# Attention pipeline: constants, rotation tables, gates and row moments moved to other slots and beats

**Profiler page.** One profiled execution on the slowest core, in us unless ns is written; L12 is line 12 of the kernel. 1 busy time (PEld: TensorE's weight loads), 2 busy tenths in 40 slices (PEclk: granted clock), 3 DMA queues, 4 the chain that ended last, 5 costly groups with the idle time before them and its releaser, 6 DMA issues.

```text
span 1705.6 us, 23707 instructions
## 1 busy us (share of the span) xinstructions
PE 1555.4 (91%) x8656; PEld 1111.5 (65%) x8656; DVE 849.6 (50%) x2372; ACT 487.8 (29%) x941; POOL 614.4 (36%) x1394
## 2 busy tenths in 40 slices
PE   4769999999999998989999999989999999999895
PEld 4547777777777776765558877545555565587773
DVE  3776778777877775545861111134444454311110
ACT  4654343433434332211002222123132200021221
POOL 1055656555655565530133434200010101333343
PEclk9778999999999997889999999999899999999998
DMA  8110011000101002114317998420000104388782
GB/s 271 39 33 20 21 21 23 20 19 20 24 22 24 20 20 87 52 61 154 124 31 229 299 281 270 108 95 7 19 25 25 44 7 166 111 278 280 225 260 55
DMA packets 132100, 165.91 MB, mean 97 GB/s; under 512 B 56870, under 2 KB 59430, under 8 KB 131728
## 3 DMA queue, kind: packets, MB, share of 16 engines
q1 hardware_dynamic: 111504, 144.30, 25.8%
q0 software_dynamic: 14336, 9.80, 3.2%
q10 hardware_dynamic: 6144, 10.29, 1.7%
HBM read 149.33 MB, written 38.80 MB: 110 GB/s over the span
## 4 chain that ended last, share of the span: by engine, by line
PE 46%; DMA 23%; DVE 14%; issue 7%; POOL 5%; ACT 5%; SPq 1%; POOLq 0%; ACTq 0%; DVEq 0%
DMA out_dram<-OB,slot 10%; PE PS L1364 10%; DMA moe_out<-OB,slot 9%; PE PS L1372 5%; PE PS L471 5%; PE PS L637 4%; PE PS L610 3%; DVE cacc L893 2%; POOL ut L1187 2%; POOL uu L1189 2%; ACT OB L1525 2%; DMA uu<-in_unit_dram 2%; PE PS L588 1%; PE PS L551 1%; DVE V L1001 1%
## 5 line engine op out<-in xcount | busy, mean ns | idle before, releaser
L1454 PE MATMUL PS<-BT,W 128*128 128x128 f32 x2048 | 244.2, 279 | 1.6 <-ACT BT L1513 1.5
L1454 PEld LDWEIGHTS PS<-BT,W 128*128 128x128 f32 x2048 | 238.3, 195 | 3.9 <-ACT BT L1513 3.0
L471 PE MATMUL PS<-XB,W 128*128 128x256 f32 x768 | 201.2, 416 | 31.3 <-ACT GT L719 9.5
L471 PEld LDWEIGHTS PS<-XB,W 128*128 128x128 f32 x768 | 154.7, 209 | 59.7 <-ACT eC L713 10.2
L1742 DVE SCALAR_TENSOR_TENSOR eth<-eth,PS 128x256 f32<-128x256 f32 x64 | 27.0, 422 | 333.5 <-ACT eth L1519 333.5
L1187 POOL TENSOR_TENSOR ut<-uu,nn 96x60 f32<-96x60 f32 (+24 forms) x496 | 148.9, 300 | 113.3 <-DMA uu<-in_unit_dram 78.8
L1364 PE MATMUL PS<-XNT,SW 128*128 128x512 f32 x384 | 171.9, 599 | 4.2 <-ACT OB L1525 4.2
L1189 POOL TENSOR_TENSOR uu<-uu,ut 96x60 f32<-96x60 f32 (+24 forms) x496 | 153.7, 310 | 38.9
L893 DVE SCALAR_TENSOR_TENSOR cacc<-raw,CW,cacc 128x256 f32<-128x256 f32 x288 | 121.1, 487 | 23.0 <-ACT cacc L702 16.6
L1364 PEld LDWEIGHTS PS<-XNT,SW 128*128 128x128 f32 x384 | 71.7, 192 | 86.7 <-issue 80.8
L1464 PE MATMUL PS<-W,hT 128*128 128x512 f32 x256 | 120.1, 593 | 0.0
(11 more groups left out here) (285 smaller groups left out, 2600.2 us busy)
## 6 DMA issues: line engine op xcount, KB each, us to landing
W<-in_w_dram SPq DMA_DIRECT2D x64, 1024.0 KB, 6.4
W<-in_w_dram SPq DMA_DIRECT2D x64, 512.0 KB, 7.4
nn<-blocks SPq DMA_DIRECT2D x16, 384.0 KB
moe_in<-XN SPq DMA_DIRECT2D x17, 256.0 KB, 2.3
X<-in_x_dram SPq DMA_DIRECT2D x4, 1024.0 KB, 12.3
moe_out<-X SPq DMA_DIRECT2D x16, 256.0 KB, 2.7
X<-moe_out SPq DMA_DIRECT2D x4, 1024.0 KB, 9.2
out_dram<-X SPq DMA_DIRECT2D x16, 256.0 KB, 2.0
```

The costliest lines, as they stand in the source:

```text
L471: ins = e.matmul(PS[:, PBANK[p], v * TB:v * TB + TB], W[:, k, ct * 128:ct * 128 + 128], XB[:, B % 3, k, :], start=k == 0, stop=k == 3)
L1454: ins = e.matmul(PS[:, bank, f * 128:f * 128 + 128], W13[:, y % NW, k, f * 128:f * 128 + 128], BT[:, x % 2, k, :], start=k == 0, stop=k == 3)
```

**Starting point.**

- median of 3 runs: 1703.02 us (1695.93 to 1707.34)
- profiled execution: 1707.7 us, span 1705.6 us
- granted TensorE clock, mean: 0.953
- busy share of the span, TensorE / VectorE / ScalarE / GpSimd: 91% / 50% / 29% / 36%
- 0 to 140 us: TensorE busy: 89.2 us of 140
- 140 to 580 us: TensorE busy: 421.1 us of 440
- 140 to 580 us: VectorE busy: 339.0 us of 440

**Reference program.**

```python
q, k, v = (silu(causal_conv4(norm(x) @ W.T)) for W in (Wq, Wk, Wv))   # 6 heads, 64 / 64 / 128 wide
g = -exp(A_log) * softplus(norm(x) @ Wa.T + dt_bias)
beta = sigmoid(norm(x) @ Wb.T)
for t in range(T):
    S = S * exp(g[t])
    S = S + k[t] * ((v[t] - k[t] @ S) * beta[t])
    o[t] = q[t] @ S
x = x + (rmsnorm(o * silu(norm(x) @ Wg.T)) * norm_w) @ Wo.T
x = x + mixture(layernorm(x))
x = x + recurrence(layernorm(x))     # mag, theta from nu_log, theta_log; the rotation tables hold cos and sin of t * theta
x = x + mixture(layernorm(x))
```

**Modification.**

- The first load of X takes two tiles instead of four; the other two come behind the first third of the weights.
- The constants move from slot 0 to slots 3 and 4. Each quarter of the tables is spread over four slots (4 to 16 in all), with its three VectorE pieces in beat 13 and its two sines in beat 11, in buffers of its own.
- The end of the gates (beta, g) moves from beat 14 of slot 2B to beat 1 of slot 2B+1; G, T, ss and what follows them move to later beats.
- The moments of the rows of X that an output slot has finished move from its beat 15 to beat 1 of the next slot, and three late transposes by two beats.
- GpSimd's first fills come behind its first power.

```diff
-TURNS = {(17 + n // 4, (8 + 2 * n) if n < 4 else 1 + 2 * (n % 4)): n for n in range(NT - 1)}
+CONST_SLOT, ROT_SLOTS = 3, (4, 7, 10, 13)
+TURNS = {(17 + n // 4, (8 + 2 * n) if n < 4 else (3 if n > 11 else 1) + 2 * (n % 4)): n for n in range(NT - 1)}
...
+        rs = sb("rs", [128, 3, 512], c=att)
+        tf, A1, A2 = rs[:, 0, :], rs[:, 1, :], rs[:, 2, :]
...
         def sp_attention(e, w):
             e.dma_start(CON[:, :], a["consts"]).then_inc(d_con, 16)
-            e.dma_start(X[:, 0:4, :], xv[:, 0:4, :]).then_inc(d_x[0], 16)
+            e.dma_start(X[:, 0:2, :], xv[:, 0:2, :]).then_inc(d_x[4], 16)
             e.dma_start(SM[:, :], a["small"]).then_inc(d_sm, 16)
             e.dma_start(WAB[:, :, :], a["wab"].rearrange("(c p) n -> p c n", p=128)).then_inc(d_wab, 16)
             e.dma_start(CW[:, :, :], a["convw"].rearrange("(c p) n -> p c n", p=128)).then_inc(d_cw, 16)
-            w.wait_ge(d_x[0], 16)
+            w.wait_ge(d_x[4], 16)
             for j in range(3):
                 e.dma_start(W[:, :, 768 * j:768 * j + 768] if j < 2 else Wg[:, :, :], wv[:, :, 768 * j:768 * j + 768]).then_inc(d_w[j], 16)
                 w.wait_ge(d_w[j], 16)
+                if j == 0:
+                    e.dma_start(X[:, 2:4, :], xv[:, 2:4, :]).then_inc(d_x[0], 16)
             e.dma_start(WO[:, :, :], a["wo"].rearrange("(c p) n -> p c n", p=128)).then_inc(d_wo, 16)
             for i in range(1, 4):
...
         def pe_attention(e, w):
...
             def proj(B, half, b):
...
-                if half == 0 and b == 4:
+                if half == 0 and b == 9:
                     w.wait_ge(*G_INI.at("ones", 0))
                     w.wait_ge(*V_XN.at("g", B))
                     w.wait_ge(*bank7[0])
...
-                if half == 0 and b == 11:
+                if half == 0 and b == 12:
                     w.wait_ge(*V_INI.at("unit", 0))
                     w.wait_ge(*V_GG.at("g2", B))
                     w.wait_ge(*bank7[0])
...
-                if half == 1 and b == 4:
+                if half == 1 and b == 9:
                     w.wait_ge(*A_NRM.at("sq", B))
                     w.wait_ge(*bank7[0])
...
         def act_attention(e, w):
...
-                    if B == 2:
-                        w.wait_ge(*A_ROT.at("s0", 3))
...
-                if half == 0 and b == 5:
+                if half == 0 and b == 10:
                     Cp = PS[:, 7, 16:28].rearrange("p (i h) -> p i h", h=H)
...
-                if half == 0 and b == 12:
+                if half == 0 and b == 13:
                     w.wait_ge(*P_GG.at("T", B))
...
-                if half == 1 and b == 1:
+                if half == 1 and b == 5:
                     w.wait_ge(*V_PROJ.at("act", 6 * B + 2))
...
-                if half == 1 and b == 6:
+                if half == 1 and b == 11:
                     w.wait_ge(*V_NRM.at("ss", B))
...
             def tables(s, b):
...
-                if s == 0 and b == 0:
+                if s == CONST_SLOT and b == 9:
...
-                if s == 0 and b == 1:
+                if s == CONST_SLOT and b == 13:
...
-                if s == 0 and b == 2:
+                if s == CONST_SLOT + 1 and b == 1:
...
-                n = s
-                tf, A1 = XB[:, 2, :, :].rearrange("p k n -> p (k n)")[:, 0:512], XB[:, 2, :, :].rearrange("p k n -> p (k n)")[:, 512:1024]
-                if n < 4 and b == 3:
-                    w.wait_ge(*V_ROT.at("b", n - 1))
-                    e.dma_start(tf, a["tidx"][:, 512 * n:512 * n + 512]).then_inc(*d_ti.did("in", n))
-                if n < 4 and b in (11, 13):
-                    j = (13 - b) // 2
-                    dst = (gs, o)[j][:, 0:4, :].rearrange("p h n -> p (h n)")
-                    w.wait_ge(*V_ROT.at("w3" if j else "w5", n))
-                    w.wait_ge(*d_tb[j].at("out", n - 1))
-
-                    e.activation(dst, A1, ACT.Sin, scale=TWO_PI).then_inc(*A_ROT.did(f"s{j}", n))
-                    w.wait_ge(*A_ROT.at(f"s{j}", n))
-                    e.dma_start(tabs[j, :, 512 * n:512 * n + 512], dst).then_inc(*d_tb[j].did("out", n))
+                for n in range(4):
+                    part = (s - ROT_SLOTS[n], b)
+                    if part == (0, 3):
+                        w.wait_ge(*V_ROT.at("b", n - 1))
+                        w.wait_ge(*d_tb[1].at("out", n - 1))
+                        e.dma_start(tf, a["tidx"][:, 512 * n:512 * n + 512]).then_inc(*d_ti.did("in", n))
+                    if part in ((2, 11), (3, 11)):
+                        j = 3 - part[0]
+                        dst = (A2, tf)[j]
+                        w.wait_ge(*V_ROT.at("w3" if j else "w5", n))
+                        w.wait_ge(*d_tb[j].at("out", n - 1))
+
+                        e.activation(dst, A1, ACT.Sin, scale=TWO_PI).then_inc(*A_ROT.did(f"s{j}", n))
+                        w.wait_ge(*A_ROT.at(f"s{j}", n))
+                        e.dma_start(tabs[j, :, 512 * n:512 * n + 512], dst).then_inc(*d_tb[j].did("out", n))
...
         def dve_attention(e, w):
...
-                if b == 14:
+                if half == 0 and b == 1:
                     z2 = za[:, tt, :]
                     w.wait_ge(*A_XN.at("be", B))
                     e.tensor_scalar(beta[:, tt, :], beta[:, tt, :], 1.0, None, ALU.add).then_inc(*V_XN.did("b1", B))
...
                     e.scalar_tensor_tensor(g[:, tt, :], sp[:, tt, :], -1.0, ea[:, :].unsqueeze(1).to_broadcast([128, 2, H]), ALU.mult, ALU.mult).then_inc(*V_XN.did("g", B))
-                if half == 0 and b == 5:
+                if half == 0 and b == 10:
                     Gp = PS[:, 7, 0:12].rearrange("p (i h) -> p i h", h=H)
...
-                if half == 0 and b == 6:
+                if half == 0 and b == 11:
                     w.wait_ge(*A_GG.at("eG", B))
...
-                if half == 1 and b == 5:
+                if half == 1 and b == 10:
                     w.wait_ge(*P_NRM.at("ss", B))
...
-                if half == 1 and b == 7:
+                if half == 1 and b == 12:
                     w.wait_ge(*A_NRM.at("rn", B))
...
-                if b == 15:
-                    w.wait_ge(*V_OUT.at("x", ch))
-                    e.bn_stats(bst[:, ch, :], X[:, ch, :]).then_inc(*V_OUT.did("st", ch))
-                    w.wait_ge(*V_OUT.at("st", ch))
-                    e.bn_aggr(bmv[:, ch, :], bst[:, ch, :]).then_inc(*V_OUT.did("ag", ch))
+                if b == 15 and ch == NT - 1:
+                    moments(ch)
+
+            def moments(ch):
+                w.wait_ge(*V_OUT.at("x", ch))
+                e.bn_stats(bst[:, ch, :], X[:, ch, :]).then_inc(*V_ST.did("st", ch))
+                w.wait_ge(*V_ST.at("st", ch))
+                e.bn_aggr(bmv[:, ch, :], bst[:, ch, :]).then_inc(*V_ST.did("ag", ch))
...
             def tables(s, b):
...
-                if n < 4 and b == 9:
-                    w.wait_ge(*d_ti.at("in", n))
-                    w.wait_ge(*V_TAB.at("u", 0))
-                    w.wait_ge(*A_ROT.at("s0", n - 1))
-                    e.tensor_scalar(A1, tf, col(5), None, ALU.mult).then_inc(*V_ROT.did("a", n))
-                    w.wait_ge(*V_ROT.at("a", n))
-                    wrap("w0", "w1", n)
-                    e.scalar_tensor_tensor(A1, tf, col(6), A1, ALU.mult, ALU.add).then_inc(*V_ROT.did("b", n))
-                    w.wait_ge(*V_ROT.at("b", n))
-                    wrap("w2", "w3", n)
-                if n < 4 and b == 12:
-                    w.wait_ge(*A_ROT.at("s1", n))
-                    e.tensor_scalar(A1, A1, 0.25, None, ALU.add).then_inc(*V_ROT.did("c", n))
-                    w.wait_ge(*V_ROT.at("c", n))
-                    wrap("w4", "w5", n)
+                for n in range(4):
+                    part = (s - ROT_SLOTS[n], b)
+                    if part == (0, 13):
+                        w.wait_ge(*d_ti.at("in", n))
+                        w.wait_ge(*V_TAB.at("u", 0))
+                        w.wait_ge(*A_ROT.at("s0", n - 1))
+                        w.wait_ge(*d_tb[0].at("out", n - 1))
+                        e.tensor_scalar(A1, tf, col(5), None, ALU.mult).then_inc(*V_ROT.did("a", n))
+                        w.wait_ge(*V_ROT.at("a", n))
+                        wrap("w0", "w1", n)
+                    if part == (1, 13):
+                        e.scalar_tensor_tensor(A1, tf, col(6), A1, ALU.mult, ALU.add).then_inc(*V_ROT.did("b", n))
+                        w.wait_ge(*V_ROT.at("b", n))
+                        wrap("w2", "w3", n)
+                    if part == (2, 13):
+                        w.wait_ge(*A_ROT.at("s1", n))
+                        e.tensor_scalar(A1, A1, 0.25, None, ALU.add).then_inc(*V_ROT.did("c", n))
+                        w.wait_ge(*V_ROT.at("c", n))
+                        wrap("w4", "w5", n)
...
             def tail(s, b):
+                if b == 1 and 0 <= s - 6 < NT - 1:
+                    moments(s - 6)
                 tables(s, b)
-                if (s, b) in ((17, 5), (20, 0)):
```

(67 more changed lines are left out.)

**Estimate beforehand.** From about 140 us TensorE bounds the attention; before that, short VectorE and ScalarE steps in program order do. Head 22 + full slots 6 - rotation 2 = 26 us off 1703 gives 1677 us, range 1660 to 1694.

**Effect.** The kernel now needs 1.3% less time.

The changed kernel takes 1677.93 us, median of 8 runs (1669.1 to 1688.71); the kernel before takes 1700.61 us, median of 8 runs beside it (1693.96 to 1714.27). The ratio is 0.9874 with a 95% interval of 0.9837 to 0.9911, which is 21 us less (0.0126 x 1700.61), 15 to 28 by the interval; the two medians differ by 22.7 us. Of the experiments' profiled executions, the one with the gates put back was a slow run (1705 us against a median of 1692), and its extra time lies behind the attention.

A forecast was written before the change was run, and what follows sets the result against it.

The forecast's parts named there:

- The constants hold up the first tile by 4.5 us, and the smaller load adds 1 or 2.: Head: first normalised tile, ready at 9.42 us, starts at 13.94 behind constants and table loads; 4.5 us, smaller load maybe 1 or 2.
- The rotation quarters cost 4 us each, 12 on the chain.: Head: rotation pieces hold VectorE and a sine delays GT; four quarters cost some 4 us each, 12 counted on the chain.
- The later gate sums and norms give 4 to 5 us through the shared PSUM bank.: Head: moving G and ss behind the second projection pair should give another 4 to 5 us through bank 7.
- Head: 22 us.: While the pipeline fills, before about 140 us: constants, smaller load, rotation quarters and later G and ss together save about 22 us.
- The full slots gain 6 us from moments and gates, and lose 2 to the rotation.: Full slots: TensorE's 7.5 us wait for V shrinks, 6 taken; rotation mostly fits VectorE's wait for the output projection, 2 charged.
- What follows the attention only shifts.: Behind the attention: this part should only shift in time; no gain or loss counted.
- The strongest counter-case: Rotation pieces and later G chain do not fit; 12 slots grow about 3.7 us each, 44 lost against 22, 1725 us; slower 0.06.

**Why the prediction was right.**

Forecast were 26 us less (1677 us); measured were 21 by the ratio and 23 by the medians (1677.93 us). The stage that gained is the one that was named, the head, where the pipeline fills, up to the first residual addition. That the time came within 1 us is partly luck: the head gave 17.2 us instead of 22, the median before was 2.4 us lower beside the changed kernel than in the forecast's base, and the changed kernel's own runs spread by 20 us.

**The main cause: VectorE and ScalarE had the recurrence's constants and rotation tables to do just where the filling pipeline waited for them.** Up to the first residual addition the kernel takes 187.9 us before the change and 170.8 after: 17.2 us. Taken step by step, from the old kernel to the new one, the addition starts at:

| | first addition | step |
|---|---|---|
| the kernel before | 187.9 us | |
| with the smaller first load, later fills and later moments | 186.3 us | 1.6 |
| and with gates, gate sums and norms in their new beats | 183.0 us | 3.4 |
| and with the table pieces and sines in slots 4 to 16 | 173.8 us | 9.2 |
| and with the constants in slots 3 and 4 (the changed kernel) | 170.8 us | 3.1 |

The three rows between the first and the last are kernels that were run with the rest of the change undone, one profiled execution each. By this order tables and constants are 12.2 of the 17.2 us. The order matters: with the gates alone put back the addition starts at 177.0 us, so that the gates' new place is worth 6.2 us instead of 3.4, and tables and constants together 9.4 instead of 12.2. They are the larger part either way; why the two overlap was not tested. The 1.6 us of the first step is not far above the half microsecond by which kernels with the same steps differ.

**Where the gain shows on TensorE.** Of the 17.2 us, 11.9 are idle time that went (54.0 to 42.1 us), and 5.3 are the same multiplies run faster, at a granted clock of 0.90 instead of 0.85. The prediction counted only waits. The rows show that a wait in the head is paid again in part: behind a wait of 4.57 us, 16 multiplies of the projection took 5.77 us, while 8 of the same kind took 1.99 us later. In the head of the kernel before, whole stretches of 5 us (60 to 65, 90 to 95) lie at 0.50, the lower of the two levels (1.2 of 2.4 GHz); in the 5 us ahead of the second TensorE had been busy for 2.12. The Trainium skill, "TensorE: Matmul & The Clock Gate", section "What's actually happening", says that the engine falls to the half clock when it has been idle and comes back under work. That stretch agrees; the falls in the full slots, told below, came while TensorE was busy.

The two parts have different sources. Tables and constants are worth 10.5 us of idle time and 1.7 of busy time (52.6 and 130.3 us with them put back in the head, 42.1 and 128.6 without). The later gates and norms gave next to no idle time: with them put back alone TensorE idled for 43.3 us instead of 42.1, but was busy for 133.7 instead of 128.6, at a granted clock of 0.86 instead of 0.90; with the tables put back as well, their later place changes idle time from 51.6 to 52.6 us and busy time from 134.7 to 130.3.

Point by point:

- *The constants hold up the first tile by 4.5 us, and the smaller load adds 1 or 2.* Right in kind; with the constants alone put back the first addition starts 3.1 us later. In the changed kernel rstd, which the first normalised tile needs, was ready 1.3 us earlier than before (8.15 against 9.42 us), and that tile started 5.8 us earlier, but it took 2.22 us instead of 0.54, so the transposes gained 4.1 us (14.63 to 10.55). The cause is a part of the change that the prediction did not look at: GpSimd's fills now run at the same time. With the fills back in front the tile took 0.55 us, and the first residual addition came 1.7 us earlier still.
- *The rotation quarters cost 4 us each, 12 on the chain.* Too high: 9.2 us measured. That the rest lay in waits that were there anyway is likely, but was not shown.
- *The later gate sums and norms give 4 to 5 us through the shared PSUM bank.* Measured 3.4 to 6.2, by the order. The waits behind it show that it worked only in part. TensorE's waits up to the first addition before (us in total, times, longest):

```profile
PE PS L471 <- ACT GT L719: 9.5, 2, 5.3
PE PS L471 <- DVE rn L931: 7.4, 2, 6.2
PE PS L471 <- ACT eC L713: 6.4, 3, 3.9
PE PS L532 <- ACT khT L744: 2.6, 1, 2.6
```

  and after:

```profile
PE PS L480 <- ACT GT L726: 8.9, 2, 4.6
PE PS L541 <- ACT khT L751: 6.4, 2, 3.2
```

  The waits for the norms (rn, 7.4 us) and for the gates' exponentials (eC, 6.4) are gone. The wait for GT, the transposed gate sums, which the prediction saw behind a sine, remains (9.5 to 8.9 us), and the change itself keeps it. The copy of GT moved from beat 12 to beat 13, and there ScalarE's order puts it behind the tanh of the last projection pair, which waits for VectorE's convolution. In the changed kernel the transposes for GT end at 34.62 us, the tanh runs at 38.16, and GT is copied at 38.69. With the gates' steps alone put back, GT stands ahead of that tanh again (41.20 and 43.85 us), and the wait for it is 4.0 us, while the waits for norms and exponentials return (6.1 and 5.7). The wait for the transposed keys (khT) also rose, from 2.6 to 6.4 us, and is 2.6 with the gates put back. So, against the kernel with the gates put back, the later beats removed 11.8 us of these waits and brought back 8.7; no run moved GT alone. What they gained came as faster multiplies (5.0 us, told above), so the forecast's size came out and its mechanism only in part.
- *Head: 22 us.* This sum was too large by 5 us: 17.2 measured, with 9.2 for the rotation instead of 12, 3.1 for the constants instead of 4.5 (the first tile lost 1.7 us to the fills), and 3.4 for the gates instead of 4 to 5.
- *The full slots gain 6 us from moments and gates, and lose 2 to the rotation.* The net nearly came out, by other terms. TensorE's wait for V fell from 7.5 to 0.8 us, and its idle time in the nine slots from the first to the tenth addition from 14.5 to 7.2. But those slots became only 3.6 us shorter (375.3 to 371.7), and the way from the first to the last addition 2.3, since TensorE's busy time rose by 3.8 us at a granted clock of 0.98 instead of 0.99.

  The rise is the clock. In the nine slots the clock fell twice before the change and five times after it, each time to 0.50 for a few microseconds in which TensorE was busy throughout. Summed over the stretches of 2 us that were granted less than 0.9, the missing share of the clock comes to an estimated 3.4 us before and 8.2 after. Without it TensorE's busy time is 357.4 and 356.4 us, and in the six other profiled kernels it is 355.4 to 356.6. The slots without it take 371.9 us before, 363.5 after, 363.9 with tables and constants done in the head and 364.5 with the tables' arithmetic left out: by this estimate the rotation cost nothing here, and the clock took back 4.8 of 8.4 us. Why it fell more often is open. All seven falls came within 1.5 us of the end of the 24 short multiplies that sum the squared norms; the change moved those from beat 4 to beat 9, but with the gates' steps put back there were still three falls. How much of the 3.6 us is real also stays open: the same full slots took 371.7, 372.7 and 374.9 us in the changed kernel, with the constants put back, and with the fills put back (363.5, 364.5 and 366.7 without the missing clock).
- *What follows the attention only shifts.* Of the 38 us between the two profiled executions 18.9 lie there, but in the eight profiled kernels of this study, with the same instructions in that part, it took 895 to 924 us, with no order that the changes would explain. It goes roughly with ScalarE's idle time ahead of copying out the experts' results, the largest part of it a wait for the scatter to DRAM: 208.4 us before, 187.4 after, 163.9 to 239.5 in the other kernels. The medians of before and after differ by 23 us, close to the 19.4 of the attention, so the measured gain needs nothing from that part.

The strongest counter-case, that the pieces and the late gate chain would not fit into the full slots, did not occur: VectorE's wait for the output projection, 24.5 us before, still had 9.1 us left.

**What to carry to other kernels.**

While a pipeline fills, engines run in order through one dependent chain, and side work that is free in the full stage lies on the critical path; move it to where the engine waits anyway, and read the room for it from that wait (here 2.2 us a slot for pieces of under 2 us). When a step is moved later, look at what it then stands behind on its own engine: GT, one beat later, stood behind a tanh and was copied 4 us after it was ready. A wait removed ahead of TensorE can also save part of the slow clock behind it (5.3 of the 17.2 us here), while in the almost full stage 3.8 of 7.3 us of removed idle time came back as busy time at a lower clock. Judge such a change by milestones in the trace, such as the first and the last of a recurring instruction, when the total varies more than the effect.

**Not expected.**

The GpSimd fills, started as the power ended, stretched a VectorE instruction of 0.54 us to 2.22 us: it began at 8.19 us, amid fills that ran back to back from 8.12 to 10.12, and ended at 10.41. The Trainium skill, "SBUF — State Buffer", section "Who interferes with whom", says that a tensor_scalar can enter a mode that needs the port shared with GpSimd, and that the one that comes later is blocked for a whole instruction. The trace agrees that it was held up, here by a row of fills and not by one. With the fills in front it took 0.55 us.

The granted clock also falls while TensorE works without a gap. In the changed kernel's full slots the stretch from 200 to 204 us is busy for all of its 4 us at a granted 0.57, with 0.78 again around 284 and 0.57 around 364 us. Around the first of these TensorE ran eight projection multiplies, then, after two other groups and eight more, the 24 short ones that sum the squared norms, then eight projection multiplies again:

```profile
191.76 1.89 PE L480 MATMUL PS<-XB,W 128*128 128x256 f32 x8
...
197.63 2.74 PE L506 MATMUL PS<-CON,sq 128*128 128x2 f32 x24
200.22 3.60 PE L480 MATMUL PS<-XB,W 128*128 128x256 f32 x8
```

The clock in two of the microseconds behind the short ones:

```profile
200.70:202.70 2.00, 2.00 (x6) 1.61 (x5) 1.04 (x2) 0.00 (x0) 0.00 (x0) 0.50 0.26 39
```

The eight multiplies take 3.60 us at the lower clock instead of 1.89. In the nine full slots all five groups of such short multiplies are followed by a fall after the change, and two of five before it; what decides it was not tested. Of the ten stretches of 40 us from 180 to 580 us two were granted 0.96 before and five after; the others 1.00.
